# Splitting the stationary operand of a row transform over the two column halves of TensorE

### What is the reference?

```python
def _dtcwt_fwd(x):
    lo = _filt(x, H0O, 3)
    hi = _filt(x, H1O, 3)
    ll = _filt(lo, H0O, 2)
    lh = _filt(lo, H1O, 2)
    hl = _filt(hi, H0O, 2)
    hh = _filt(hi, H1O, 2)
    ...
# in the bands, per block of 16 channels: two complex layers
    r1 = relu(mult(xr, w1[0]) - mult(xi, w1[1]) + b1[0])
    i1 = relu(mult(xr, w1[1]) + mult(xi, w1[0]) + b1[1])
    r2 = mult(r1, w2[0]) - mult(i1, w2[1]) + b2[0]
    i2 = mult(r1, w2[1]) + mult(i1, w2[0]) + b2[1]
# then the inverse transform, and x + result
```

### What does the change do?

Each matmul of `row_step` becomes two: the stationary operand's columns 0 to 63 go to the first half of the array's columns and write PSUM partitions 0 to 63, its columns 64 to 127 go to the other half and write partitions 64 to 127. The moving operand, its columns, the order of the sums and the waits stay. A row step has 24 matmuls in place of 12.

```diff
-                        o = PS[:, banks + jp, :]
-                        mm(o[:, 0:112], low, f[:, 112:224], start=(part == 0), stop=False, skip_group_check=True)
+                        halves = slice(0, 64), slice(64, 128)
+                        for c in halves:
+                            mm(PS[c, banks + jp, 0:112], low[:, c], f[:, 112:224], start=(part == 0), stop=False,
+                               skip_group_check=True)
                         if part == 0:
-                            mm(o[:, 0:112], low, f[:, 224:336], start=False, stop=False, skip_group_check=True)
-                        i = mm(o[:, 112:336], high, f[:, 0:224], start=False, stop=(part == 1), skip_group_check=True)
+                            for c in halves:
+                                mm(PS[c, banks + jp, 0:112], low[:, c], f[:, 224:336], start=False, stop=False,
+                                   skip_group_check=True)
+                        for c in halves:
+                            i = mm(PS[c, banks + jp, 112:336], high[:, c], f[:, 0:224], start=False, stop=(part == 1),
+                                   skip_group_check=True)
                         if part == 0:
-                            mm(o[:, 224:336], high, f[:, 224:336], start=False, stop=False, skip_group_check=True)
+                            for c in halves:
+                                mm(PS[c, banks + jp, 224:336], high[:, c], f[:, 224:336], start=False, stop=False,
+                                   skip_group_check=True)
                 i.then_inc(S["s2_done"], 1)
```

### What did one profiled run look like?

One profiled execution on the slowest core, in us unless ns is written; L12 is line 12 of the kernel. 1 busy time (PEld: TensorE's weight loads), 2 busy tenths in 40 slices (PEclk: granted clock), 3 DMA queues, 4 the chain that ended last, 5 costly groups with the idle time before them and its releaser, 6 DMA issues.

```text
span 483.5 us, 18199 instructions; the slowest of 8 cores (478.9 to 483.5 us)
## 1 busy us (share of the span) xinstructions
PE 415.6 (86%) x8136; PEld 371.0 (77%) x8136; DVE 351.6 (73%) x538; ACT 280.8 (58%) x435; POOL 169.7 (35%) x163
## 2 busy tenths in 40 slices
PE   0059999988889897999899899988789999999896
PEld 0059988866669895777898899866667998777896
DVE  3588997879976987777675434687986878787443
ACT  1095974767775555898423233467686555888321
POOL 1082557234452323444111345314452211555000
PEclk9998999999999998999999999999999999999998
DMA  8965994200000556300796600000000122000022
GB/s 188 279 137 101 196 189 105 57 4 3 3 3 19 132 137 150 91 3 3 177 234 144 149 1 3 1 2 3 3 3 3 36 53 52 3 4 3 19 53 68
DMA packets 42238, 34.04 MB, mean 70 GB/s; under 512 B 33952, under 2 KB 37808, under 8 KB 42160
## 3 DMA queue, kind: packets, MB, share of 16 engines
q1 hardware_dynamic: 42160, 32.88, 30.1%
HBM read 13.01 MB, written 6.42 MB: 40 GB/s over the span
## 4 chain that ended last, share of the span: by engine, by line
PE 45%; DVE 20%; ACT 10%; SPq 7%; issue 6%; POOL 4%; DMA 4%; DVEq 0%; ACTq 0%
PE PS L592 6%; PE PS L528 6%; PE PS L656 5%; ACT zr L934 5%; POOL R L1506 4%; PE PS L679 4%; DVE Y L1079 3%; DVE TL L1282 3%; DVE zr L1251 3%; DMA out<-O 2%; DVE R L1259 2%; PE PS L617 2%; PE PS L535 2%; PE PS L576 2%; PE PS L641 2%
## 5 line engine op out<-in xcount | busy, mean ns | idle before, releaser
L1506 POOL TENSOR_TENSOR R<-zr,R 128x672 f16<-128x672 f32 x52 | 76.0, 1461 | 101.5 <-DVE R L1259 101.5
L528 PE MATMUL PS<-w,xs 128*128 128x192 f16 (+2 forms) x840 | 62.3, 233 | 7.5 <-DVE w L1165 5.3
L528 PEld LDWEIGHTS PS<-w,xs 128*128 128x128 f16 x840 | 59.9, 99 | 8.7 <-issue 7.1
L1079 DVE TENSOR_TENSOR Y<-PS,Y 128x768 f16<-128x768 f32 x56 | 53.6, 957 | 17.4 <-ACT Y L942 17.4
L934 ACT ACTIVATE zr<-PS,b1s 128x448 f32<-128x448 f32 x112 | 54.6, 539 | 12.7 <-PE PS L592 6.2
L592 PE MATMUL PS<-zr,m1w 64*128 64x336 f16 x672 | 58.8, 307 | 2.8 <-ACT zr L934 1.9
L925 ACT ACTIVATE zr<-PS,scol 128x672 f16<-128x672 f32 x56 | 45.8, 822 | 24.3 <-PE PS L576 22.4
L955 ACT CAST I<-PS 112x896 f16<-112x896 f32 x32 | 29.0, 907 | 51.0 <-PE PS L656 51.0
L573 PE MATMUL PS<-k_rowf,T 112*128 112x112 f16 x224 | 44.6, 216 | 14.7 <-DVE zr L1251 10.0
L1251 DVE SCALAR_TENSOR_TENSOR zr<-PS,scol,zr 128x672 f16<-128x672 f32 x56 | 51.0, 914 | 7.5 <-ACT zr L925 7.2
L1079 DVE TENSOR_TENSOR I<-PS,I 112x896 f16<-112x896 f32 x32 | 34.9, 1090 | 29.2 <-ACT I L955 29.2
(11 more groups left out here) (139 smaller groups left out, 966.4 us busy)
## 6 DMA issues: line engine op xcount, KB each, us to landing
xc<-in_x SPq DMA_DIRECT2D x28, 224.0 KB, 5.0
out<-O SPq DMA_DIRECT2D x32, 196.0 KB, 2.6
xs<-xring SPq DMA_DIRECT2D x28, 114.0 KB, 4.0
Y<-in_x SPq DMA_DIRECT2D x14, 224.0 KB, 6.8
T<-xs SPq DMA_DIRECT2D x10, 228.0 KB, 4.6
zr<-in_cw SPq DMA_DIRECT2D x2, 864.0 KB, 8.9
xp<-xring SPq DMA_DIRECT2D x28, 57.0 KB, 3.1
T<-xring SPq DMA_DIRECT2D x12, 114.0 KB, 2.4
```

What stands on the lines that cost most here:

```text
L528: mm(o[:, lo * C:(hi + 1) * C], xsw[:, bass.ds((kk * ROWS + row) * WP + dx, LW)], w16[:, w0:w0 + (hi - lo + 1) * C], start=(row == 0 and d ...
L1079: return v.tensor_tensor(o, a, b_, op)
L1506: v.tensor_tensor(bands(slot, 1), rt[:, slot, :, :, :], bands(slot, 0), ALU.subtract).then_inc(S["r_lo"], 1)
```

### How fast was the old version?

| what | value |
|---|---|
| median of 3 runs | 486.24 us (484.95 to 486.27) |
| the profiled execution's own time | 485.29 us |
| its span, slowest core | 483.5 us |
| granted TensorE clock, cores | 0.984 to 0.990 |
| PE busy | 415.6 us, 86%, 8136 matmuls |
| DVE busy | 351.6 us, 73% |
| ACT busy | 280.8 us, 58% |
| POOL busy | 169.7 us, 35% |
| share of the chain that ended last | PE 45%, DVE 20%, ACT 10% |
| row transform, L573, 112 columns | x224, mean 216 ns |
| row transform, L576, 224 columns | x224, mean 261 ns |
| PE idle before L573 | 14.7 us, most of it (10.0) for DVE zr L1251 |

### Did it help?

The kernel needs nearly the same time, 0.47% more.

The changed kernel takes 488.12 us (median of 11 runs, 485.47 to 490.15) against 485.75 us (median of 11): the ratio is 1.0047, with a 95% interval of 1.0028 to 1.0065. It is slower by 0.5%. A second measurement in a later session gave 489.05 us against 485.94 us, ratio 1.0058 (1.0028 to 1.0089).

A forecast was written before the change was run, and what follows sets the result against it. The prediction took TensorE's path to bound every step of the mixing stage. Saving 4.4 us at shape switches less 1.7 us for stagger gave 2.7 us, partly hidden, partly helped by shorter waits: 483.6 us, range 479.5 to 488.0.

The forecast's parts named there:

- The pace of the halves: Row step's matmul pairs on two column halves: they run side by side, 33 ns a pair in L617, so pace holds.
- the stagger: Row step: the offset between the two column halves adds some 0.03 us per step, 1.7 us over 56 steps.
- The rival that was named: Row step: halves overlap only for short streams, 15 ns more a pair, 10 us less 4 us, 492 us; slower 0.24.
- The switch between shapes: From the second mix (L617) to the row step: the tile-shape switch falls away, 0.10 us saved each; the one to L592 stays.
- What of it reaches the end: Mixing stage: the chain holds all row steps, so their gain reaches the end for most steps; 2.7 us net.
- 44 row steps: Those of the 56 row steps that follow the second mix (L617), 11 in 14; at 0.10 us each, 4.4 us saved.

### Why was the prediction wrong?

Forecast were 483.6 us and a faster kernel, with a range up to 488.0 us; measured were 488.12 us against 485.75, 0.5% slower.

**The pace of the halves: right, but for the stagger.** The forecast took from the second complex layer's pairs, 33 ns for two streams of 64 columns, that two column halves run side by side and that loads and issue keep up. In the changed kernel a pair of 112 columns takes 0.05 us and one of 224 takes 0.10 us, as a single whole matmul did. The rival that was named, 15 ns more for each pair and 492 us, didn't come about. The Trainium skill, TensorEngine Tiling (Array Packing), Restrictions, says that column tiling turns off the fast weight load; the trace shows the row step's load of 64 columns with 110 ns against 98 ns for a whole one, and the pace shows none of it. The 0.03 us a step that the forecast took off for the stagger of the halves didn't come about either: from the row step's first matmul to the next layer's first it takes 0.88 us before and after.

**The switch between shapes: about right in size.** The forecast put it at 0.10 us. The row step now starts 0.40 to 0.44 us after the start of the column-half matmuls ahead of it, where it was 0.50 us.

**What of it reaches the end: the step that was mis-sized.** The forecast multiplied 0.10 us by 44 row steps, 4.4 us less 1.7 us for the stagger. It held that the chain passes every row step, so that its gain counts in each. Measured are some 0.2 us in all. Gained were 0.2 to 0.3 us in each of two stretches: from 306 us to the end of TensorE's work 171.15 us against 171.37, and in the first image's second mixing stage, from 198 to 236 us, 37.45 against 37.71 (means of the cores). The first image's first unit gave 0.27 us back (86.25 against 85.98 us from its first row step to that of the second unit). Three loops that don't pass the switch in each step set the pace. In the first unit's mixing VectorE is busy for 14.0 of 15.0 us (116 to 131 us) and a step takes 3.67 us before and after. In the first steps of the second unit all results of the second layer go to the same PSUM banks, so that layer waits for the eviction of its last result, and a step takes 3.00 us before and after; the 0.10 us is there as a longer wait. In the later steps a loop through ScalarE, VectorE and GpSimd takes 5.79 us for two steps and passes one switch; it fell to 5.74 us. The chain of the kernel before has this loop from 432 to 450 us; the forecast went by the stretch from 402 to 420 us.

**What was missing: code is fetched through the same DMA engines.** The forecast had no term for the 1344 more instructions. This is the main cause of the slowdown: they move the ends of TensorE's code blocks, 256 instructions and one 16 KB transfer each. One request for a block, made 0.8 us ahead of a burst of some 2.7 MB of transfers at 228 us in the kernel before, is made 0.7 us behind its start in the changed one. On 2 to 4 of 8 cores, in one profiled execution each of the changed kernel and of two others with the request at that place, the block then starts to arrive 7 to 8 us after the request in place of 0.3 to 3 us, and TensorE stands still for 1.8 to 2.9 us; the slowest of 8 cores is the one that counts. (In the first profiled execution of the changed kernel, a fast one with 486.95 us, no core had this request late.) With 156 idle instructions at the start of the kernel before, so that the request falls 0.8 us behind, and nothing else changed, the time was 488.70 us against 486.31 us, ratio 1.0048. With 100 idle instructions at the start of the changed kernel the request falls 1.0 us ahead of the burst again, and the ratio was 1.0003 (0.9981 to 1.0026). With the change in the second image alone, behind the burst, it was 1.0003 too. With 24 instructions added to each step by splitting the first complex layer's matmuls, and no column halves, it was 1.0084.

That the place of the block ends makes the loss is shown by these runs. How it does is shown in part: the late block is one way to a slow core. The other is a wait of the second image's convolution of 2.0 to 2.9 us, for VectorE, which is held 3.6 to 4.4 us by a store of the first image's output. It stands on 4 of 8 cores of the changed kernel and of the kernel before with 156 idle instructions, on cores without the late block too, and on none of the kernel before, where that wait is at most 1.5 us. In the kernel with the 156 idle instructions the stretch from the start of the burst to the second image's column transform takes 81.9 us with the late block alone, 81.6 and 82.0 with this wait alone, 81.9 and 85.1 with both, and 78.4 to 79.2 with neither (78.1 to 80.1 in the kernel before).

In the second session the mean of the changed kernel's cores moved little, 482.31 us against 481.86 us, and their spread went from 1.32 to 2.42 us; the mean of the slowest core went from 483.98 to 486.46 us. So a profile of one execution can look no slower than the one of before, as the first did, with cores of 479.0 to 483.9 us.

The Trainium skill, Runtime: NRT & Kernel Launch, Instruction fetch mechanics, tells of refills in 16 KiB blocks of 256 instructions by a DMA queue of the sequencer, and calls their cost mostly hidden. The traces agree with the blocks (64 packets of 16 KB for some 16,500 loads, matmuls and waits of TensorE), and with hidden for nearly all of them; while the engines are full the cost was up to 2.9 us for a block.

**What stays open.** In the changed kernel TensorE also waits 0 to 1.8 us for a block near 198 us, where the block ahead lasts 4.3 us. The wait is there with the 100 idle instructions as well, so it isn't the main cause, but what it costs alone wasn't tried. With the two large transfers cut down, all waits at block ends from 228 to 250 us were gone and the ratio fell to 1.0014 (0.9998 to 1.0029) rather than under 1: the convolution of the second image waits up to 2.6 us for VectorE, and VectorE 4.05 us for the store. Why the store lands late on some cores and not on others was not found, nor what the place of the block ends has to do with it.

### What carries over to other kernels?

Before a matmul is split, count the instructions as well as the columns: a block of code is a DMA transfer, and TensorE must be able to run on one block for as long as the next may take to arrive through full queues. Look at the waits on "issue" core by core, and keep large bursts of transfers from starting just ahead of a request for code. A change of well under 1% in a kernel with many instructions can be the place of its block ends and nothing else; the same kernel with some idle instructions at its start tells.

A gain on an engine is multiplied by the rounds of the loop that sets the pace, not by the number of times the operation stands in the chain.

### What did the runs show of the hardware?

A switch of TensorE between column halves and the whole array costs 0.06 to 0.10 us from start to start (0.13 us, against 0.03 to 0.07 us for a first matmul with the same shape as the one ahead).

TensorE stops at the end of a code block until the next has come, and its matmuls start again 1.3 to 1.8 us after the end of the packet (27 stops of over 1 us in the eight profiled executions, for blocks asked for from 227 to 239 us). From the crossing of one end to the end of the next packet it took mostly 1 to 3 us, and up to 9.4 us for requests from 228 to 238 us, in the burst; a block lasts 4 to 13 us.

A long stop costs more than itself. After 2.27 us without work on core 0 of the changed kernel the matmuls start 0.09 us apart rather than 0.05:

```profile
242.71 0.21 PE L675 MATMUL PS<-k_irest,x 128*128 128x112 f16 x1
245.19 0.27 PE L677 MATMUL PS<-k_irest,x 112*128 112x112 f16 x1 [2.27 <-issue]
245.26 0.30 PE L675 MATMUL PS<-k_irest,x 128*128 128x112 f16 x1
245.35 0.30 PE L677 MATMUL PS<-k_irest,x 112*128 112x112 f16 x1
```

The granted clock of this core from 236 to 251 us is 0.89 on average, between its levels of 1.2 and 2.4 GHz, and 1.00 on the cores that didn't stop for long.
